# Output bias of a projection: from products on TensorE to additions on GpSimd

### Which function is being tuned?

```python
x_proj, z = jnp.split(x @ W_in + b_in, 2, axis=-1)      # 512 -> 2 x 1024
xc = causal_depthwise_conv(x_proj, conv_w, 4 taps) + conv_b
h_t = tanh(xc_t @ A + h_{t-1})                          # 16 states, 1024 steps in sequence
ys = h @ C.T + Dp * xc
attn = (sigmoid(z) * ys) @ W_out + b_out                # 1024 -> 512: b_out is what the change moves
x1 = layernorm(x + attn)                                # x is the residual input
f = silu(layernorm(x1) @ w1 + fc1_bias)                 # 512 -> 2048, w1 and w2 dequantized
out = layernorm(x1 + 0.5 * (f @ w2 + fc2_bias))         # 2048 -> 512
```

### Which lines change?

TensorE no longer adds the bias to the four PSUM banks (8 products of 32 rows for each chunk, with the bias split in two halves), and VectorE's setup for it goes. The bias stays in a buffer of its own in f32, and GpSimd adds it in place to each token tile of the residual input: for the chunk `R.m` at the end of step 13 (tiles 0 and 1), step 14 (tile 2) and step 16 (tile 3), for chunk 0 between its gate outputs, for the last chunk ahead of the closing loop. The residual sum on VectorE waits for these additions in place of the load.

```diff
+X_BIAS = {13: (0, 1), 14: (2,), 16: (3,)}
...
-        bias_hl = sb("bias_hl", [P, 2, D], F16)
-        bias_one = sb("bias_one", [P, P], F16)
+        bout = sb("bout", [P, D], F32)
...
-            def setup_bias():
...
             def residual(c, t):
                 dve.wait_ge(s_o_ps, nth(c, 4, t + 1))
-                dve.wait_ge(s_xres_in, nth(c, 16, 16))
+                dve.wait_ge(s_xb, nth(c, 4, t + 1))
...
         @block.gpsimd
+            def x_bias(c, t):
+                pool.wait_ge(s_xres_in, nth(c, 16, 16))
+                x = xr_of(c)[:, t, :]
+                nc.gpsimd.tensor_tensor(x, x, bout[:, :], ALU.add).then_inc(s_xb, 1)
...
                     if R.has_d and s == STEP_R2 + TT - 1:
                         ln3_rstd(R.d)
+                    if R.has_m:
+                        for t in X_BIAS.get(s, ()):
+                            x_bias(R.m, t)
...
             for e in range(GATE_POOL - 1, KE):
                 y_lo(0, e)
+                if e < GATE_POOL - 1 + TT:
+                    x_bias(0, e - GATE_POOL + 1)
             rounds(body)
...
                 ln12_rstd(a)
+                for t in range(TT):
+                    x_bias(LAST, t)
...
-            def out_bias():
-                for part in range(2):
-                    for t in range(TT):
-                        rows = slice(32 * t, 32 * t + 32)
-                        nc.tensor.matmul(acc_bank[t][:, :], bias_one[rows, :], bias_hl[rows, part, :],
-                                         start=False, stop=False, tile_position=(32 * t, 0))
...
-                if k == 1 and t == 0:
-                    out_bias()
```

More of the change, by code:

```diff
@@ L265, in seq_block_kernel @@
         s_xres_in = sem("x_loaded")
-        s_bias = sem("bias_rows_set")
+        s_xb = sem("x_plus_bias")
         s_xp_ps = sem("xp_psum")
@@ L322, in seq_block_kernel @@
         ct_raw = f_ring[0:3 * NS, 0:2, :, :].rearrange("p a b c -> p (a b c)").bitcast(F32)
-        bout = f_ring[:, 2, :, :].rearrange("p a b -> p (a b)").bitcast(F32)
         xr_last = xT_ring[:, (LAST - 1) % 2, :, :, :].rearrange("p q k t -> p (q k t)").bitcast(F32)\
@@ L487, in _ @@
             for dst, src in ((a_sb[:, :, :], a_d), (selu[:, :], selu_d), (selh[:, :, :, :], selh_d),
-                             (ct_raw, ct_d), (ident[:, :], ident_d), (bout, bout_d)):
+                             (ct_raw, ct_d), (ident[:, :], ident_d), (bout[:, :], bout_d)):
                 sp.dma_start(dst, src).then_inc(s_const, 16)
@@ L932, in x_lo @@
                                         ALU.subtract).then_inc(s_xlo, 1)
-            def setup_bias():
-                dve.wait_ge(s_pool0, 4)
-                for t in range(TT):
[L938 to L942, removed]
             def split_first(half):
@@ L1192, in first_rounds @@
                 setup_ct()
-                setup_bias()
                 split_piece(5)
@@ L1373, in _ @@
             nc.gpsimd.memset(ct3[:, :], 0.0).then_inc(s_pool0, 1)
-            nc.gpsimd.memset(bias_one[:, :], 0.0).then_inc(s_pool0, 1)
             pool.wait_ge(s_const, 16 * 7)
-            pool.wait_ge(s_pool0, 4)
+            pool.wait_ge(s_pool0, 3)
             for n in range(N_FLOAT, N_FLOAT + Q_POOL):
@@ L1743, in first_rounds @@
                 pe.wait_ge(s_ct, 2)
-                pe.wait_ge(s_bias, TT + 2)
                 for e in range(3):
```

### What did one profiled run look like?

One profiled execution on the slowest core, in us unless ns is written; L12 is line 12 of the kernel. 1 busy time (PEld: TensorE's weight loads), 2 busy tenths in 40 slices (PEclk: granted clock), 3 DMA queues, 4 the chain that ended last, 5 costly groups with the idle time before them and its releaser, 6 DMA issues.

```text
span 2138.5 us, 32353 instructions
## 1 busy us (share of the span) xinstructions
PE 2085.4 (98%) x10262; PEld 909.8 (43%) x10262; DVE 1763.1 (82%) x2808; ACT 1612.6 (75%) x3207; POOL 1124.8 (53%) x912
## 2 busy tenths in 40 slices
PE   8899999999999999999999999999999999999896
PEld 3344444444444444444444444444444444444332
DVE  8777887978878788887888879788787888876887
ACT  5777868787787877878778687877878778786576
POOL 0427366362754627556373663627546275563767
PEclk9999999999999999999999999999999999999999
DMA  6400001010000100001000010100001000010001
GB/s 217 148 11 13 28 21 40 1 50 11 30 31 1 50 11 30 30 21 41 1 31 30 20 40 1 51 11 29 31 1 50 11 30 30 21 40 1 21 1 40
DMA packets 15355, 68.19 MB, mean 32 GB/s; under 512 B 1952, under 2 KB 3616, under 8 KB 9936
## 3 DMA queue, kind: packets, MB, share of 16 engines
q1 hardware_dynamic: 15184, 66.10, 8.8%
HBM read 49.32 MB, written 16.78 MB: 31 GB/s over the span
## 4 chain that ended last, share of the span: by engine, by line
PE 78%; DVE 9%; issue 7%; ACT 2%; POOL 2%; DMA 1%; DVEq 0%; SPq 0%; ACTq 0%; POOLq 0%
PE work L1424 9%; PE work L1425 9%; PE work L1426 9%; PE work L1556 9%; PE work L1546 8%; PE work L1557 8%; PE work L1547 8%; PE acc L1424 4%; PE acc L1425 4%; PE acc L1426 4%; DVE ffn_tmp L1049 3%; PE acc L1480 1%; PE work L1575 1%; DVE zT L1069 1%; PE work L1493 1%
## 5 line engine op out<-in xcount | busy, mean ns | idle before, releaser
L1049 DVE SCALAR_TENSOR_TENSOR ffn_tmp<-work,par,ffn_tmp 128x512 f32<-128x512 f32 x768 | 573.5, 747 | 157.3 <-PE work L1547 126.4
L1330 POOL TENSOR_TENSOR zT<-zT,tmp 128x512 f32<-128x512 f32 x419 | 555.6, 1335 | 150.7 <-ACT tmp L625 147.3
L1321 POOL TENSOR_TENSOR f_ring<-ffn_tmp,f_ring 128x512 f16<-128x512 f32 x256 | 296.6, 1159 | 466.2 <-ACT f_ring L608 465.9
L1069 DVE SCALAR_TENSOR_TENSOR zT<-work,par,zT 128x512 f32<-128x512 f32 x541 | 401.5, 745 | 135.4 <-PE work L1557 134.6
L625 ACT ACTIVATE tmp<-work,par 128x512 f32<-128x512 f32 x419 | 286.0, 684 | 242.2 <-PE work L1557 239.0
L1556 PE MATMUL work<-f_ring,q 128*128 128x512 f16 x1024 | 390.2, 381 | 11.7 <-DVE zT L1069 2.3
L1557 PE MATMUL work<-f_ring,q 128*128 128x512 f16 x1024 | 388.6, 379 | 0.0
L1424 PE MATMUL work<-xT_ring,win 128*128 128x512 f16 x992 | 376.5, 380 | 2.9 <-issue 1.9
L1425 PE MATMUL work<-xT_ring,win 128*128 128x512 f16 x992 | 376.0, 379 | 0.0
L1426 PE MATMUL work<-xT_ring,win 128*128 128x512 f16 x992 | 376.0, 379 | 0.0
L1546 PE MATMUL work<-nT,q 128*128 128x512 f16 x960 | 365.3, 381 | 9.9 <-DVE ffn_tmp L1049 4.3
(11 more groups left out here) (138 smaller groups left out, 2715.4 us busy)
## 6 DMA issues: line engine op xcount, KB each, us to landing
xr<-x_dram SPq DMA_DIRECT2D x15, 1024.0 KB, 4.8
out_dram<-x1b SPq DMA_DIRECT2D x15, 1024.0 KB, 3.8
conv_acc<-xT_dram SPq DMA_DIRECT2D x28, 512.0 KB, 3.7
x1b<-q_dram SPq DMA_DIRECT2D x4, 1024.0 KB, 5.1
ffn_tmp<-q_dram SPq DMA_DIRECT2D x4, 1024.0 KB, 4.8
ffn_tmp<-win_dram SPq DMA_DIRECT2D x2, 1024.0 KB, 9.0
xr<-xT_dram SPq DMA_DIRECT2D x2, 512.0 KB, 5.1
x1b<-win_dram SPq DMA_DIRECT2D x2, 512.0 KB, 6.2
```

The source lines that it names most:

```text
L1049: nc.vector.scalar_tensor_tensor(fa[:, s % 2, :], bank(c, "fc1", (s, g))[:, :], col(COL_S1 + KD * s + g), fa[:, s % 2, :], ALU.mult, ALU.a ...
L1069: nc.vector.scalar_tensor_tensor(zT[:, m, :], src[:, :], scale, zT[:, m, :], ALU.mult, ALU.add).then_inc(s_zd, 1)
L1321: nc.gpsimd.tensor_tensor(f_ring[:, q, 1, :], fs[:, s % 2, :], f_ring[:, q, 0, :], ALU.subtract).then_inc(s_flo, 1)
L1330: nc.gpsimd.tensor_tensor(zT[:, m, :], zT[:, m, :], tmp[:, m - 2, :], ALU.add).then_inc(s_zp, 1)
```

### How fast was the old version?

| what | value |
|---|---|
| median of 3 runs | 2142.02 us (2140.82 to 2142.59) |
| time of the profiled execution | 2140.25 us |
| its span | 2138.5 us |
| granted TensorE clock | 0.995 of full speed |
| PE busy | 2085.4 us (98%) |
| DVE busy | 1763.1 us (82%) |
| ACT busy | 1612.6 us (75%) |
| POOL busy | 1124.8 us (53%) |

### Did it help?

The edit hardly moved the run time (+0.18%).

The changed kernel takes 2144.77 us (median of 22 runs, 2143.32 to 2148.72), against 2140.51 us for the kernel before in runs beside it (22 runs). The ratio is 1.0018, with a 95% interval of 1.0013 to 1.0024: it is slower by 0.18%, some 4 us. Single executions of the kernel before lie between 2137.6 and 2144.1 us. The profiled execution of the changed kernel has a span of 2142.1 us, against 2138.5 before.

The account below looks back on a forecast made before the run. TensorE, busy 98% of the span, was taken to bound the kernel. The terms, -10.3 us for removed products, +11.9 us for waits in step 14 and +1 us for the first chunk, gave 2144.5 us, range 2134 to 2151 us.

Parts of the forecast that it names:

- The saving: TensorE, bias products of each chunk: removing them saves 0.64 us in each of 16 chunks, 10.3 us, nearly all kept.
- The stall: Step 14: tile 2's addition delays block 14's low half past 0.4 us slack; TensorE waits 0.85 us, 11.9 us in 14 rounds.
- Nothing gives it back: After the step 14 wait: no later pause in the round would recover the 11.9 us.
- The other tiles fall into pauses: GpSimd, steps 13 and 16: the additions there fall into pauses, 1.28 us in step 16; no cost counted.
- The first chunk: Chunk 0: additions stand between gate outputs that TensorE waits for, another 1 us.
- The last chunk: Additions ahead of the closing loop: the forecast sum has no term for them.
- the stall would be caught up: Where TensorE waits for VectorE anyway: most of 10.3 us stays, near 2134 us; chance of over 0.2% faster 0.26.
- VectorE release the gate output earlier: Gate output against TensorE's steps: most of 10.3 us stays, near 2134 us; chance of over 0.2% faster 0.26.
- additions of 1.5 us: GpSimd additions beside VectorE: wait of 1.1 us, about 2148 us; chance of over 0.2% slower 0.31.

### Why was the prediction right?

The change makes the kernel slower by 0.18% (2144.77 us against 2140.51), although it takes 0.64 us of TensorE's work out of every round. The main cause is one of the four GpSimd additions, that of token tile 2 in step 14. It stands just ahead of the operation that forms the low half of feed-forward block 14, and TensorE waits for that: the product that needs it starts 1.16 us after the one before it, in place of 0.216. This stall of 0.94 us comes in 13 of the 14 steady rounds, 12.2 us. The round went from 129.87 to 130.16 us, which is -0.64 + 0.94 = +0.30. With the same addition left in step 14 but moved ahead of the gate output's low half, where GpSimd sits idle, the kernel took 2135.44 us beside 2142.12 for the kernel before, and the round 129.45 us.

- **The saving.** The prediction took 0.64 us for each chunk from the distance between the product before the eight bias products and the one behind them (0.86 us, less 0.216), 10.3 us in all, and expected it to be kept. In the rounds it was: without products and without additions the round took 129.24 us, 0.64 less than before, and the kernel 12.6 us less (interval 9 to 16 us). The Trainium skill, page "TensorE: Matmul & The Clock Gate", section "Why this matters for your kernels", says that small products in distinct row groups run concurrently, and gives 3.07 times the speed for four of 32 rows and 512 columns. The trace agrees in kind: eight products filled 0.64 us, where eight full ones 0.216 us apart would fill 1.73, which is 2.7 times. Whoever counts the bias products as eight full ones expects 2.7 times the gain that is there.
- **The stall.** The prediction read a slack of 0.4 us for the low half of block 14 and a stall of 0.85 us in 14 rounds; it was 0.94 us in 13. The product started some 0.1 us behind the end of the low half, and that belongs to the wait. The stall followed the delay one for one: with the bias products kept and a cheaper GpSimd operation in the places of the additions, the low half came 1.00 us later instead of 1.23, TensorE stood still for 0.70 us, and the kernel took 2151.30 us against 2142.09. With tile 2 in step 15, where the slack is 0.85 us, the stall was 0.37 us and the time 2137.02 us.
- **Nothing gives it back.** The prediction saw no later pause that would catch the stall up. The period bears that out: the 0.94 us is in it in full.
- **The other tiles fall into pauses.** Right for the rounds: with tile 2 in step 16 and tile 3 in step 17 all four additions were made, and the round took 129.23 us, as without any (2132.75 us against 2142.12).
- **The first chunk.** The prediction added 1 us for the additions between the gate outputs of the first chunk. That term has no support. The first of the steady rounds came 0.5 us earlier than before (189.38 in place of 189.88 us). In other runs with the same opening it came between 188.8 and 191.0, so one trace cannot size this term.
- **The last chunk.** The prediction put its additions at nothing. They cost 1.0 us: a small VectorE subtraction beside them took 1.32 us in place of 0.23 (0.22 with no additions), and TensorE waited for it. That it is the size of the term for the first chunk is chance.
- **The rivals.** That the stall would be caught up, for 2134 us, did not happen. Nor did VectorE release the gate output earlier once the bias products were gone: it was done 42.48 us behind a fixed product of the round, where it was 42.47 before. Neither did additions of 1.5 us come about: their median was 1.28. What the prediction did not have is that the place of an addition also counts against VectorE. With tiles 2 and 3 both at the end of step 16 the stall at the low half went, but VectorE's subtraction for the next chunk took 1.57 us in place of 0.68, TensorE lost 0.43 us a round for it, and only 4.1 us were won (2137.95 us).

That the time came out within 0.3 us of 2144.5 is luck. The prediction started from 2142.0 us, the median of three executions, and added 2.5; beside the changed kernel the kernel before took 2140.51 us, and the difference was 4.3 us (2.8 to 5.1). So the start was 1.5 us too high and the difference 1.8 us too low. In the traces the difference is 3.7 us: the stall was 0.09 us longer than forecast in 13 rounds, which is 1.1 us, and the terms outside these rounds nearly cancelled. What is no luck is the mechanism and its size a round: +0.21 us expected, +0.29 measured.

### What carries over to other kernels?

A half-idle engine has no room on average, it has room in places. Before moving work onto it, read for each place what stands behind it in the queue, when that is needed and how much slack it has; in the queue, an operation is free in front of a long enough wait and costs its length less the slack in front of a needed result. Here the places of one or two additions of 1.28 us decided between 2144.8 us and about 2133 to 2135 us. Once it is placed, also look at which operations of VectorE run beside it: that cost 0.43 us a round in one place, 0.22 in another, and 1.0 us at the last chunk.

### What did the runs show of the hardware?

- GpSimd held up VectorE operations that worked on SBUF tensors alone. The subtraction of two SBUF tensors (128x512) took 0.68 us alone and 1.57 us when it began 0.24 us into a GpSimd addition of 1.28 us; the multiply-adds of the convolution, with two such inputs, took 0.91 to 1.10 us in place of 0.74 in the kernel before, beside its own GpSimd operations. All of these ended 0.55 us behind the end of the GpSimd operation that they began in, however early they had begun, so they read as if they waited for its end; this was not tested by itself.
- Some VectorE operations with one input were held as well: a multiply (L978 before) took 0.74 us in place of 0.54, and a cast 1.38 in place of 0.42 beside the additions of the first chunk, and both ended 0.28 us behind GpSimd. The statistics operation of the layernorm, also with one input (L1000 before, 0.69 us), was not held. VectorE operations with one operand in PSUM took 0.75 us beside the same additions, as alone. The Trainium skill, page "GPSIMD Engine Reference", section "Key points", says that GpSimd shares its SBUF interfaces with VectorE and contends with operations in a 2-port mode or with two SBUF inputs. For two inputs the traces agree; whether the one-input operations that were held ran in such a mode, no run shows.
- A GpSimd addition of a tensor to itself took 1.04 us, that of two different tensors 1.28 us, in the same shape and type (128x512 f32). A stand-in for a suspected cost has to read as many tensors as the original.
